# One VectorE block exchange for the end of the S4D phase, and one predicated copy for three merges of a table lookup

**Profiler page.** The page is one execution under the profiler, slowest core; times in us unless marked ns, Lnnn a source line. Parts: engine busy times, 40 slices in busy tenths (PEclk is TensorE's granted clock), DMA queues, the critical chain, the costliest instruction groups (busy, mean ns, idle before and its releaser), DMA issues. The chain is left out here.

```text
span 466.3 us, 5593 instructions; the slowest of 8 cores (459.1 to 466.3 us)
## 1 busy us (share of the span) xinstructions
PE 353.2 (76%) x1864; PEld 252.2 (54%) x1864; DVE 399.5 (86%) x588; ACT 312.5 (67%) x440; POOL 184.1 (39%) x166
## 2 busy tenths in 40 slices
PE   0008756489899789997955567359996899999997
PEld 0007756464574364433544467258874688874442
DVE  5999999886698998787997799799999888999942
ACT  1129997898479356396589878556654489999900
POOL 8699970310000400200167696999994000000000
PEclk9999787688998979999998977679999798988889
DMA  7750000530045462311243113113110011110002
GB/s 163 203 181 1 1 2 2 150 86 1 0 135 163 161 219 101 125 45 31 68 162 96 46 76 91 50 42 93 45 46 0 1 45 45 48 45 22 0 1 90
DMA packets 10735, 33.64 MB, mean 72 GB/s; under 512 B 2833, under 2 KB 3537, under 8 KB 9170
## 3 DMA queue, kind: packets, MB, share of 16 engines
q1 hardware_dynamic: 10418, 33.15, 22.9%
q10 hardware_dynamic: 288, 0.13, 0.1%
HBM read 32.16 MB, written 1.11 MB: 71 GB/s over the span
## 5 line engine op out<-in xcount | busy, mean ns | idle before, releaser
L201 ACT ACTIVATE lu_leaf<-lu_word,lu_lut,lu_step 128x1024 f32<-128x1024 uint8 (+2 forms) x119 | 138.5, 1198 | 35.0 <-DVE lu_w L214 16.1
L214 DVE COPY_PREDICATED lu_leaf<-lu_word,lu_leaf 128x1024 f32<-128x1024 uint8 (+2 forms) x68 | 87.8, 1328 | 3.3 <-ACT lu_leaf L201 3.2
L214 DVE COPY_PREDICATED lu_w<-lu_word,lu_leaf 128x1024 f32<-128x1024 uint8 (+2 forms) x51 | 66.0, 1296 | 2.2 <-ACT lu_w L201 0.8
L1516 POOL TENSOR_TENSOR sc_states<-sc_du,sc_bs 128x1024 f32<-128x1024 f32 x21 | 53.6, 2559 | 14.6 <-DVE sc_states L1730 11.1
L1523 POOL TENSOR_TENSOR sc_states<-sc_states,sc_cs 128x1024 f32<-128x1024 f32 x22 | 53.1, 2419 | 13.3 <-DVE sc_states L1753 13.2
L624 PE MATMUL PS<-s_QB,lu_w 128*32 128x64 f32 x256 | 19.9, 256 | 40.1 <-ACT s_QB L451 34.8
L1199 PE MATMUL PS<-home,w 128*128 128x512 f32 x96 | 49.3, 678 | 0.5 <-ACT w L900 0.5
L1583 ACT ACTIVATE PS<-sc_dt,sc_A 128x256 f32<-128x256 f32 x88 | 37.5, 464 | 16.6 <-DVE PS L1753 10.2
L1950 PE MATMUL PS<-ident,sc_states 128*128 128x128 f32 x256 | 40.0, 314 | 11.1 <-POOL sc_states L1523 10.6
L1970 PE MATMUL PS<-sc_zT,lu_w 128*128 128x256 f32 (+1 forms) x176 | 44.1, 418 | 1.1 <-ACT sc_zT L1621 1.1
L1950 PEld LDWEIGHTS PS<-ident,sc_states 128*128 128x128 f32 x256 | 35.6, 165 | 14.2 <-POOL sc_states L1523 12.7
(11 more groups left out here) (245 smaller groups left out, 677.7 us busy)
## 6 DMA issues: line engine op xcount, KB each, us to landing
lu_word<-in_idx SPq DMA_DIRECT2D x15, 512.0 KB, 3.8
home<-in_W SPq DMA_DIRECT2D x6, 1024.0 KB, 6.1
home<-in_w_attn SPq DMA_DIRECT2D x4, 1024.0 KB, 15.7
sc_bs<-rows SPq DMA_DIRECT2D x8, 512.0 KB, 4.8
sc_cs<-rows SPq DMA_DIRECT2D x8, 512.0 KB, 4.4
w<-in_W SPq DMA_DIRECT2D x2, 1024.0 KB, 7.4
out_h<-h SPq DMA_DIRECT2D x4, 256.0 KB, 2.1
lu_w<-in_b SPq DMA_DIRECT2D x2, 256.0 KB, 5.8
```

Of the source, the lines that this page charges most:

```text
L201: eng.activation(out, self.bit(c, 0), ACT.Identity, bias=self.lut[:, 2 * j:2 * j + 1], scale=self.step16[:, j:j + 1]).then_inc(self.leaf_r, 1)
L214: eng.copy_predicated(part(to), self.bit(c, bit + 1), part(src)).then_inc(self.merged, 1)
L1516: eng.tensor_tensor(bu[:, m % RING], du[:, p], part_of(bs, m), ALU.mult).then_inc(bu_s, 1)
```

**Timings so far.**

| What | Value |
|---|---|
| time, median of 3 | 468.1 us (467.14 to 468.65) |
| profiled execution | 468.17 us, span of its slowest core 466.3 us |
| spans of the 8 cores | 459.1 to 466.3 us |
| busy: VectorE, TensorE, ScalarE, GpSimd | 399.5, 353.2, 312.5, 184.1 us |
| 60 to 90 us (end of S4D): VectorE, ScalarE, TensorE busy | 26.67, 25.86, 16.34 us |
| 90 to 125 us (attention begins): the same | 27.13, 27.88, 30.63 us |
| 300 to 350 us (scan): the same | 47.03, 28.06, 42.80 us |
| 400 to 430 us (last layer): the same | 29.35, 27.24, 30.00 us |
| `copy_predicated` (L214), 119 in all | 153.8 us of VectorE |

**Computes.**

```python
dA_log = jnp.log(dA)
V = jnp.exp(dA_log[:, :, None] * l)
K = 2.0 * jnp.einsum('chn,hnl->chl', Ct, V).real          # S4D: gives h
...
h = h + _L0_attn_ref(_layernorm(h, axis=-1), ...)          # linear attention
h = h + _L0_ffn_ref(_layernorm(h, axis=-1), ...)           # routed feed-forward
h = h + _L1_attn_ref(_layernorm(h, axis=-1), ...)          # selective scan
h = h + _L1_ffn_ref(_layernorm(h, axis=-1), ...)           # ghost feed-forward
...
def _ghost_linear(x, idx, lut):
    w = lut[idx]                                           # 16 values
    return jnp.einsum('bsh,oh->bso', x, w)
```

**Change tried.** S4D's end is done by VectorE: for each sequence one `transpose` (an exchange within 32x32 blocks) reads the sums in PSUM and writes 128x1024 elements of `h`. The pieces that ScalarE and VectorE copied, TensorE's 16 transposes and ScalarE's two copies to `h` go. The fourth matrix of `w_attn` is loaded without a wait for S4D's end. Three of a chunk's seven merges become one predicated copy of 128x3072 elements, with the mask broadcast; it waits for all eight leaves. The leaves' order, the merge that frees each, and the lists of parts change too, as do two lists of the scan: `VECTOR_C` (states whose product with C VectorE takes) and `TURNED_B` (states whose product with B doesn't run on GpSimd).

```diff
--- before.py
+++ after.py
@@ -43,10 +43,10 @@
 RING = 6
 AHEAD = 3
 SPAN = 4
-VECTOR_C = ((0, 5, 13, ), (1, 2, 4, 6, 9, 12, 15, ))
-
-
-TURNED_B = ((3, 4, 6, 7, 8, 9, 11, 12, 14, 15, ), ())
+VECTOR_C = ((0, 1, 5, ), (1, 2, 4, 6, 8, 9, 15, ))
+
+
+TURNED_B = ((3, 4, 6, 7, 8, 11, 13, 14, 15, ), ())
 LAG = (2, 1)
 VA = P + HPB
 
@@ -68,7 +68,7 @@
 LCH = [(at, min(LW, GU_COLS - at)) for at in range(0, GU_COLS, LW)] + \
       [(at, min(LW, WCOLS - at)) for at in range(GU_COLS, WCOLS, LW)]
 GU_CH = (GU_COLS + LW - 1) // LW
-LEAF_ORDER = (1, 3, 7, 5, 0, 2, 6, 4)
+LEAF_ORDER = (1, 0, 3, 7, 5, 2, 6, 4)
 
 
 WORDS = 3
@@ -77,7 +77,8 @@
 KEEP = sum(1 << (at + b) for b, at in enumerate(COPIES))
 BIT0 = float(1 << COPIES[0])
 
-LEAF_FREE = {1: 1, 3: 2, 7: 3, 5: 4, 2: 5, 6: 6, 4: 7}
+LEAF_FREE = {1: 1, 3: 4, 7: 4, 5: 4, 2: 5, 6: 6, 4: 7}
+LEAF_PART = {1: 1, 3: 2, 7: 2, 5: 2, 2: 5, 6: 6, 4: 7}
 
 
 VECTOR_SPREADS = 3
@@ -102,15 +103,15 @@
 
 
 
-POWERS_PARTS = (0, 0, 2, 3)
-SUMS_PARTS = 4
-A_PARTS = (13, 2, 0, 6, 6, 3, 0, 2, 2, 9)
-ROUTER_PARTS = (1, 4)
-F_PARTS = [1, 1, 8]
-SCAN_PARTS = (2, 2, 3, 0)
+POWERS_PARTS = (0, 0, 0, 6)
+SUMS_PARTS = 0
+A_PARTS = (15, 3, 0, 6, 6, 3, 0, 0, 2, 11)
+ROUTER_PARTS = (1, 3)
+F_PARTS = [1, 3, 8]
+SCAN_PARTS = (2, 0, 3, 0)
 N_PARTS = ([0, 0, 0, 0, 0, 0, 0, 0, 0, 0, 0, 0, 0, 1, 1, 0],
-           [0, 0, 0, 0, 0, 0, 0, 1, 0, 1, 2, 1, 1, 0, 0, 1])
-LAST_PARTS = 9
+           [0, 0, 0, 0, 0, 0, 0, 1, 0, 1, 2, 1, 0, 0, 0, 0])
+LAST_PARTS = 11
 GATE_PARTS = 3
 
 
@@ -204,8 +205,7 @@
     def merge(self, eng, c, m):
 
         at, n = LCH[c]
-        to, src, bit, made, merged = ((0, 1, 0, 5, 0), (2, 3, 0, 6, 0), (6, 7, 0, 7, 0), (4, 5, 0, 8, 0),
-                                      (0, 2, 1, 8, 2), (4, 6, 1, 8, 4), (0, 4, 2, 8, 6))[m]
+        to, src, bit, made, merged = {0: (0, 1, 0, 2, 0), 4: (0, 2, 1, 8, 4), 5: (4, 6, 1, 8, 4), 6: (0, 4, 2, 8, 6)}[m]
 
         eng.wait_ge(self.leaf_r, 8 * c + made)
         if merged:
@@ -213,11 +213,20 @@
         part = lambda j: (self.leaf[:, j - 1, 0:n] if j else self.w[:, at:at + n])
         eng.copy_predicated(part(to), self.bit(c, bit + 1), part(src)).then_inc(self.merged, 1)
 
+    def three_merges(self, eng, c):
+
+        n = LCH[c][1]
+        eng.wait_ge(self.leaf_r, 8 * (c + 1))
+        mask = self.bit(c, 1).unsqueeze(1).broadcast_to([P, 3, n])
+        eng.copy_predicated(self.leaf[:, 1:6:2, 0:n], mask, self.leaf[:, 2:7:2, 0:n]).then_inc(self.merged, 3)
+
     def vector_parts(self, eng, place):
 
         while self.parts < PARTS_BY[place]:
             c, part = divmod(self.parts, 9)
-            if part < 7:
+            if part == 1:
+                self.three_merges(eng, c)
+            elif part in (0, 4, 5, 6):
                 self.merge(eng, c, part)
             elif part == 7 and c + 2 < VECTOR_SPREADS:
                 self.spread(eng, c + 2)
@@ -244,7 +253,7 @@
 
         c, part = divmod(PARTS_BY[place], 9)
         ready = 0
-        while ahead and ready < 8 and LEAF_FREE.get(LEAF_ORDER[ready], 0) <= part:
+        while ahead and ready < 8 and LEAF_PART.get(LEAF_ORDER[ready], 0) <= part:
             ready += 1
         return min(8 * (c + 1) + ready, 8 * len(LCH))
 
@@ -297,8 +306,7 @@
         cg = [flat_h[:, j * 2 * P * NB:(j + 1) * 2 * P * NB].rearrange("p (r a c) -> p r a c", r=2, a=P) for j in range(3)]
         OUT = 4
 
-        LG = P // L0
-        sums = C["home"][:, 2 * KB * DM:3 * KB * DM].rearrange("p (c m a) -> p c m a", c=NB, m=HH * L1 // LG)
+        sums = PS[:, OUT:OUT + 4, :].rearrange("p b f -> p (b f)").rearrange("p (a h l c) -> p c h l a", a=HC, h=HH, c=NB)
         HALF = HC // 2
         LAST = NCH - 1
 
@@ -310,9 +318,8 @@
         e_done, par, ones_set = sem("e_done"), sem("par"), sem("ones_set")
         g_in, low_powers, w_steps, w_ready = sem("g_in"), sem("low_powers"), sem("w_steps"), sem("w_ready")
         pr_high, pr_table, cg_r, first_r = sem("pr_high"), sem("pr_table"), sem("cg_r"), sem("first_r")
-        qb_zero, q_ready, qb_ready, prod, evac, by_token, h_done = (
-            sem(n) for n in ("qb_zero", "q_ready", "qb_ready", "prod", "evac", "by_token", "h_done"))
-        evac_v = sem("evac_v")
+        qb_zero, q_ready, qb_ready, prod, h_done = (
+            sem(n) for n in ("qb_zero", "q_ready", "qb_ready", "prod", "h_done"))
 
         dt, ea, a, b, om, op, D, rD, t0, t1 = (mid[:, j, :] for j in range(10))
         G_STEPS = 12
@@ -340,15 +347,6 @@
                 m = 1 << k
                 power = lambda j, width: tables(k, j, first, last).unsqueeze(2).broadcast_to([P, n, width])
                 times(eng, step, settle, t[:, :, 0:n, 0:m], v[:, :, 0:n, 0:m], w[:, :, :, m:2 * m], w[:, :, :, 0:m], power, m)
-
-        def moved(i, s, g, bank=None):
-
-            banks, first, n = (slice(0, 2), 0, HALF) if bank is None else (slice(bank, bank + 1), bank * HALF // 2, HALF // 2)
-            at = i * HC + s * HALF + first
-            out = sums[g * L0:(g + 1) * L0, :, :, at:at + n].rearrange("p c m a -> p a m c")
-            src = PS[i * L0:(i + 1) * L0, OUT + 2 * s:OUT + 2 * s + 2, :][:, banks, :].rearrange("p b f -> p (b f)").rearrange(
-                "p (a m g c) -> p g a m c", a=n, g=LG, c=NB)[:, g]
-            return out, src
 
         block = ctx.enter_context(nc.Block())
 
@@ -366,12 +364,9 @@
             for name in ("bk", "bv", "bo", "Wr", "br"):
                 tile = C[name]
                 eng.dma_start(tile[:, :], d[name].unsqueeze(0).broadcast_to([P, tile.shape[1]])).then_inc(C["bias_in"], 16)
-            for j in (0, 1, 3):
+            for j in range(4):
                 eng.dma_start(wa[:, j], d["w_attn"][j]).then_inc(C["wa_in"][j], 16)
             lu.load_to(eng, "sums")
-
-            eng.wait_ge(by_token, NB)
-            eng.dma_start(wa[:, 2], d["w_attn"][2]).then_inc(C["wa_in"][2], 16)
 
         @block.gpsimd
         def _(eng):
@@ -457,13 +452,6 @@
                     eng.wait_ge(qb_ready, 2 * (i - 1) * HH)
                 eng.activation(Q[:, i % 2, :, :, 0:NB], cg[2][:, :, i * HC:(i + 1) * HC, :], ACT.Copy).then_inc(first_r, 1)
 
-            def evacuate(i):
-                for s in range(2):
-                    eng.wait_ge(prod, 2 * i + 1 + s)
-                    for g in range(LG):
-                        out, src = moved(i, s, g, 0 if (i, s) == (LAST, 1) else None)
-                        eng.activation(out, src, ACT.Copy).then_inc(evac, 1)
-
             first(0)
             first(1)
             for k in range(HIGH):
@@ -477,15 +465,8 @@
                 spread(i)
                 if i + 2 < NCH and i:
                     first(i + 2)
-                evacuate(i - 1)
                 lu.scalar_leaves(eng, ("powers", i - 1))
-            evacuate(NCH - 1)
-            lu.more_leaves(eng, 2)
-            for c in range(NB):
-                eng.wait_ge(by_token, c + 1)
-                eng.activation(h[:, c], PS[:, c * T:(c + 1) * T, :], ACT.Copy).then_inc(h_done, 1)
-                if c == 0:
-                    lu.more_leaves(eng, 1)
+            lu.scalar_leaves(eng, "sums")
 
         @block.vector
         def _(eng):
@@ -599,13 +580,17 @@
             lu.spread(eng, 1)
             lu.keep(eng, 1)
             lu.vector_parts(eng, ("powers", NCH - 1))
+
+            def by_token(c):
+
+                eng.transpose(h[:, c].rearrange("p t (l m) -> p t l m", l=L1), sums[:, c]).then_inc(h_done, 1)
+
             eng.wait_ge(prod, 2 * NCH)
-            for g in range(LG):
-                out, src = moved(LAST, 1, g, 1)
-                eng.tensor_copy(out, src).then_inc(evac_v, 1)
-            lu.vector_parts(eng, "sums")
+            by_token(0)
             eng.wait_ge(h_done, 1)
             statistics(eng, [h[:, 0, t, :] for t in range(T)], C["st1"], C["mv1"], C["ve1"], C["st1_s"], 0, C["mv1_r"])
+            by_token(1)
+            lu.vector_parts(eng, "sums")
 
         @block.tensor
         def _(eng):
@@ -648,16 +633,6 @@
             half_chunk(LAST - 1, 0)
             two_halves((LAST - 1, 1), (LAST, 0))
             half_chunk(LAST, 1)
-
-            eng.wait_ge(evac, LG * 2 * NCH)
-            eng.wait_ge(evac_v, LG)
-            eng.wait_ge(made, 3)
-            per_half = L1 // LG
-            for c in range(NB):
-                for hh in range(HH):
-                    for g in range(per_half):
-                        ins = eng.transpose(PS[:, c * T + hh, g * P:(g + 1) * P], sums[:, c, hh * per_half + g, :], ident[:, :])
-                ins.then_inc(by_token, 1)
 
 
 def keep_warm(eng, PS, bank, ident, times):
@@ -1651,7 +1626,7 @@
                     coming = ("states", i, n + 1) if n + 1 < SS else ("states", i + 1, 0) if front else ("states", i, n)
                     lu.few_leaves(eng, ("states", i, n), coming, 1)
 
-            lu.more_leaves(eng, 4)
+            lu.more_leaves(eng, 5)
             eng.wait_ge(c_in, 6 * 16)
             eng.activation(A[:, :, :], al[:, :, :], ACT.Exp).then_inc(c_a, 1)
```

**Effect.** Change in run time: +3.5%.

The change made the kernel slower: 484.55 us (median of 4, 481.43 to 486.98) against 468.15 us (median of 4) for the kernel before on the same chip. The ratio is 1.0352, with a 95% interval from 1.0246 to 1.0459. In a second call on another chip the ratio was 1.0228 (1.0173 to 1.0283). There 12 of the 13 executions of the kernel before had one or both dies at a lower granted clock, which makes that ratio too small (against the one without, 458.5 us, the kernel after with 487.1 us takes 6.2% more); such executions are left out of the times further down, and the stages of whole kernels are compared on the core with the shortest span in the profiled execution.

The account below looks back on a forecast made before the run. The prediction took S4D's end to be bound by a chain, not an engine's load, the scan by waits through VectorE and the last 93 us by TensorE: 468.1 - 4.2 - 1.5 + 1.5 = 463.9 us, between 459.5 and 467.7.

Parts of the forecast that it names:

- The exchange costs about 1.2 us and statistics start at about 82.8 us: At S4D's end: VectorE's 128x1024 exchange takes about 1.2 us, so statistics start at about 82.8 us, 4.2 us earlier.
- The 4.2 us gained at the statistics are mostly kept through attention: In attention after S4D's end: a chain through TensorE follows, so most of the 4.2 us earlier start is kept.
- The single copy takes about 3.4 us and saves 0.3 us a chunk, some 4 us of VectorE in all: In the lookup: three merges in one take about 3.4 us instead of 3.84; the saving counts only in the scan.
- The last 93 us are TensorE without a gap, nothing is won there: In the kernel's last 93 us: TensorE runs without a gap, so the change wins nothing there.
- Scan: 1.5 us less: In the scan: waits run through VectorE, and cheaper merges plus about one merge and one keep fewer save 1.5 us.
- 1.5 us against it for clock and late leaves: Before attention's transposes TensorE idles about 9 us and may start at lower clock; ScalarE's leaves start later: 1.5 us lost.
- The strongest way to end slower (VectorE and ScalarE take turns, 470 us): In ten or so chunks before the scan VectorE waits 1 us or more each, losing 4 us; any slowdown over 0.3%: 0.12.

**Why the prediction was wrong.**

The forecast was 463.9 us, a gain of 4.2 us; measured were 484.55 us, 16.4 us more than before.

**Main cause.** The lookup's new form, not S4D's new end. With S4D's new end alone and the old lookup the kernel took 455.9 us, where the kernel before took 456.4 and 457.2; its shortest core ended at 446.9 us. With the new lookup as well the shortest core ended at 473.5 us, 26.6 us later. Of these the single copy of three is 12.9 us: three copies in a row, all else equal, ended at 460.6 us. The other 13.7 us are the new leaf order with the lists that go with it (the new lists with the old merges ended at 457.2 us, 10.3 us over the old lists). These parts don't add freely: under the old lists the new order cost 19 us in the scan alone. The figures compare single cores on two chips, on both of which the kernel before had 449.5 us. On the first chip, where it had 459.1 us, the whole change cost 16.2 us between shortest cores (475.3 us after), and that loss was not split.

**How the single copy costs.** It does so in two places. Ahead of the scan it starts only when all eight leaves are there, and the feed-forward's bias, which VectorE adds behind it, comes late: TensorE waits 4.5 to 4.7 us for it on all eight cores. Three copies that all wait for eight leaves give 4.5 us as well, three that wait for their own leaves 2.4 us, whether they release early or late. In the last layer the release counts: the copy frees three leaf buffers at its end, and ScalarE's next leaf 3 needs the first of them. VectorE's timeline after the change shows the closed loop of the last layer:

```profile
407.71 3.84 DVE L221 COPY_PREDICATED lu_leaf<-lu_word,lu_leaf 128x3072 f32<-128x3072 uint8 x1
...
420.07 0.42 DVE L1766 SCALAR_TENSOR_TENSOR sc_bs<-sc_bs,PS 128x256 f32<-128x256 f32 x1 [0.96 <-ACT sc_bs L1604]
...
420.86 3.83 DVE L221 COPY_PREDICATED lu_leaf<-lu_word,lu_leaf 128x3072 f32<-128x3072 uint8 x1
```

And ScalarE's between the two copies:

```profile
411.64 1.24 ACT L202 ACTIVATE lu_leaf<-lu_word,lu_lut,lu_step 128x1024 f32<-128x1024 uint8 x1 [2.23 <-DVE lu_leaf L221]
412.79 1.04 ACT L193 ACTIVATE lu_word<-lu_word 128x1024 int32<-128x1024 int32 x1
413.74 2.36 ACT L202 ACTIVATE lu_leaf<-lu_word,lu_lut,lu_step 128x1024 f32<-128x1024 uint8 x2
416.01 0.36 ACT L1604 ACTIVATE sc_bs<-PS 128x256 f32<-128x256 f32 x1
416.27 3.50 ACT L202 ACTIVATE lu_leaf<-lu_word,lu_lut,lu_step 128x1024 f32<-128x1024 uint8 x3
419.67 0.36 ACT L1604 ACTIVATE sc_bs<-PS 128x256 f32<-128x256 f32 x1
```

Copy 3.84, step to ScalarE 0.09, six leaves, a spread and two tanh 8.40 (411.64 to 420.04), step 0.03, VectorE's gate (the two operations that take up the second tanh) 0.79: 13.15 us for a chunk of 1,024 columns. Before the change VectorE worked through a chunk without a gap in 11.97 us, measured from its step on a chunk's words to the same step for the next chunk:

```profile
400.44 0.69 DVE L186 TENSOR_SCALAR lu_word<-lu_word 128x1024 int32<-128x1024 int32 x1
...
412.41 0.69 DVE L186 TENSOR_SCALAR lu_word<-lu_word 128x1024 int32<-128x1024 int32 x1
```

The copy stands behind a gate that needs ScalarE's second tanh, and that tanh stands behind the chunk's last leaf. So starting the merges earlier than the eighth leaf doesn't open this loop. Three copies in a row that all wait for eight leaves but release one by one took 90.7 to 91.0 us for the last layer, three that start early but release together 97.0 to 98.8 us, the single copy 101 us.

Point by point:

- *The exchange costs about 1.2 us and statistics start at about 82.8 us.* It took 1.24 us and they started at 83.26 us. Right to within 0.5 us.
- *The 4.2 us gained at the statistics are mostly kept through attention.* This step failed. The first weight product moved from 94.72 to 94.17 us only. Under the new lists 17 of ScalarE's leaves instead of 15 stand ahead of its copy of the transposed tokens, and the last two wait for merges of the next chunk. With 15 the product started at 90.9 us. Even there, with S4D's new end alone, only 0.9 us of the gain (slowest core) or 2.6 us (shortest core) was left at the kernel's end.
- *The single copy takes about 3.4 us and saves 0.3 us a chunk, some 4 us of VectorE in all.* It took 3.84 us, as three copies in a row do. The start-to-start step of about 1.2 us already was the whole price of a merge, and I took an overhead off it that wasn't there. (For 17 chunks the sum would have been 5 us, not 4.) The page "Perfetto Trace Analysis" of the Trainium skill, "Optimizing Scalar/DVE Operations", gives an access overhead of about 60 ns for each operation of VectorE on SBUF and says that grouping can help. By that, an estimate, two instructions fewer would save 0.12 us a chunk. This case's measurement decides against it: nothing was saved.
- *The last 93 us are TensorE without a gap, nothing is won there.* Nothing was won, but I didn't ask what could be lost, and the sum had no term for it. This is the second step that failed. VectorE was busy 29.35 of 30 us there (400 to 430 us): it was as full as TensorE. That stage now takes 101 us on every core of the first chip, whether its clock is 0.866 or 0.905; before it took 91 to 96 us.
- *Scan: 1.5 us less.* The scan took 153.1 instead of 151.7 us on the slowest cores, although the lists take four parts out of it (three merges and a keep), not the two I counted.
- *1.5 us against it for clock and late leaves.* This term was far too small: on the slowest cores the way to the scan alone got 9.5 us longer. Both mechanisms were there. TensorE waited 10.99, 3.01 and 4.62 us and ran at its lower level behind each wait: 9.63 instead of 8.57 us at attention's start (over all cores the medians are 9.7 and 9.2 us), 5.82 instead of 3.65 us in the first half of the feed-forward, and 6.27 instead of 3.67 us at its end. Only the last is on all eight cores (5.2 to 6.3 against 3.67 us). From 188 to 204 us the slowest core's granted clock was 0.58, and before the change 1.00. The page "TensorE: Matmul & The Clock Gate" of the Trainium skill, Part 1, says that the array runs at 1.2 GHz after idleness and at 2.4 GHz once it has been busy. The trace agrees: eight transposes of 128x128 took 1.97 us behind the wait and 1.04 us later. From 90 to 125 us the mean granted clock was 0.79 after the change and 0.82 before it.
- *The strongest way to end slower (VectorE and ScalarE take turns, 470 us).* This is what happened, but I gave it 4 us, in the chunks before the scan, and a small chance. (4 us over the time before would be 472 us, not 470.) Ahead of the scan the slowest cores lost 9.5 us, and the last layer, which I had left out, lost 5.1 more.

Left open: how the single copy's 12.9 us divide between its late start and its late release, 2 to 4 us of what it costs in the last layer, why the new leaf order under the old lists takes 19 us more in the scan, and how the first chip's 16 us divide.

**What to carry to other kernels.**

Before merging several instructions of an engine into one, look at their start-to-start time, since if it already equals the work there is nothing to save. Then list what each of them waits for and what it frees: one large instruction starts with its last input and frees everything at its end. Work queued behind it on the same engine comes late (a wait of 4.5 instead of 2.4 us here), and a neighbour engine that lives on those buffers then runs in a closed loop with it (13.1 instead of 12.1 us a chunk). A stage where one engine has no gap can still be lost, if a second engine there is nearly as full. Hand-tuned lists of where work is placed belong to one form of that work: when only the form changes, test both the old lists and the new with both forms.

**What the runs showed of the hardware.**

- A predicated copy of 128x3072 elements with a mask broadcast over three blocks took 3.84 us, three of 128x1024 in a row 3.8 to 3.9 us. A merge that needed the result started 3.95 us after the large copy began.
- VectorE's exchange of 32x32 blocks of 128x1024 elements, read from PSUM with a stride of 64 elements across four banks, took 1.24 us, as much as a plain two-input operation of that size (1.22 us).
- The kernel before ended on its shortest core at 459.1 us on one chip and at 449.5 us on another, the kernel after at 475.3 and 473.5 us, so the ratio of the two depends on the chip. After the change the last layer took 100.8 to 102.4 us on all cores with clocks from 0.866 to 0.913. That a kernel bound by the turns of VectorE and ScalarE gains less from a better TensorE clock fits this, but no run shows it by itself.
- On the slowest core the granted clock was 0.58 in the 16 us from 188 us on, behind a 3 us wait of TensorE, and the stretch from the router's products to the second half of the feed-forward's first product took 14.9 us, where the slowest core of the kernel before had 10.1 us at 1.00; the other cores with the same wait took 11.4 to 12.2 us.
